# Attention in pairs of key tiles: fewer and wider copies, rope part and mask of the scores in two matmuls

## Chip, cores and metric

One Trainium2 chip, all 8 cores. Each core does one of the 8 batch elements by itself, in fp32 throughout. The time is device microseconds (us) of the slowest core; the median of several runs is quoted. Most products are made in the fp32r form of TensorE, with each operand split into a high part and what is left (low), as high x high + high x low + low x high.

## The reference

```python
def reference(x, ctx_2048, itok_BxS_0_1023, ...):
    x = x + _L0_xattn_ref(_layernorm(x, axis=-1), ctx_2048, itok_BxS_0_1023, ...)
    x = x + _L0_ffn_ref(_layernorm(x, axis=-1), L0_ffn_weight, L0_ffn_bias)
    return x

def _L0_xattn_ref(q, kv, seg_id, W_kvc, W_dq, W_uq, W_qr, W_uk, W_kr, W_uv, W_o):
    kv_c = kv @ W_kvc                      # 750 keys, 256 numbers each
    q_c = q @ W_dq                         # 224 queries, 384 numbers each
    ...                                    # 16 heads of 128, and 64 rope numbers per head
    q_rope = _rope(q_rope, lq)
    k_rope = _rope(kv_c @ W_kr, lk)
    scores = (q_nope . k_nope + q_rope . k_rope) * scale
    good = (k_ids <= seg_id) & (k_ids >= seg_id - 8)
    attn = jax.nn.softmax(jnp.where(good, scores, -1e30), axis=-1)
    out = einsum('bhqk,bkhd->bqhd', attn, v)
    return out.reshape(b, lq, H * HD) @ W_o
```

The second layer is one product with the signs of a 1024x1024 weight, scaled by the mean magnitude of its row, plus a bias. A query looks at 9 keys only, those from `seg_id - 8` to `seg_id`.

## The kernel before

**Stages, in the order of TensorE's queue.** (1) A table with a row for each of the 750 keys: 128 columns of rope key (the 64 numbers twice, fp32), 256 columns of compressed key, high, and 256 of the same, low. (2) The query compression, 48 matmuls. (3) Eight pairs of heads `p`: `query(p, v)` projects, `swap(p)` and VectorE's `rotate(p)` do the rope, `absorb(p)` multiplies the non-rope query by `W_uk`, so that scores can be taken against the compressed keys. (4) Attention. (5) `value(i)`, 8 units of `W_uv`. (6) `project(h)` and the second half of `W_o`, 32 units. (7) Layer norm and the second layer.

**How attention is tiled.** The 224 queries are 32 groups of 7; a group has 7 x 9 = 63 key slots, padded to 64. A tile `t` (16 of them) is 2 groups: 128 key slots, and 2 x 16 heads x 7 = 224 query columns. GpSimd fetches the 128 table rows of a tile by an indirect DMA (`gather(t)`, line 377): tiles 0 to 11 between its weight splits in stage 3, tiles 12 to 15 after line 406.

**One tile through the engines.** TensorE `keys_t(t)` turns the gathered rows into 5 blocks of 128 columns (lines 1090, 1093). ScalarE `keys_high(t)` copies them out of PSUM in two copies, 384 and 256 columns wide (503, 504). VectorE `keys_low(t)` takes the low part of the rope block (798). TensorE `score(t)` has 10 matmuls: the mask, a bf16 product of a mask tile with one-hot query columns (1165), 6 for the compressed keys (1172), and 3 for rope (`three`, 986 to 988, with `heads_split` as operand); ScalarE `scores_copy(t)` copies the two diagonal 64x112 blocks (555); TensorE `turn(t)` transposes them so that queries stand on partitions (1186). For two tiles (a block `n`) together, VectorE does `softmax_max(n)` (864, 866), ScalarE `exp(n)` (546), VectorE `softmax_norm(n)` (874, 876, 878). TensorE `probs_t(t)` transposes back (1194), ScalarE `probs_high(t)` (565) and VectorE `probs_low(t)` (884) split the probabilities, in two 64x112 halves each, TensorE `weighted(t)` makes 6 matmuls with the gathered keys (986 to 988, with `probs_t` as operand), ScalarE `sums_high(t)` (570) and VectorE `sums_low(t)` (890) split their result.

**What sets the order.** Every engine runs its own queue strictly as written; semaphores tie them together. TensorE's loop (1209 to 1227) does for each `t`: `keys_t(t+1)`, `turn(t-1)`, `score(t)`, `probs_t(t-4)`, `weighted(t-5)` (`LAG = 5`). VectorE's loop (892 to 902): `keys_low(t+1)`, then at odd `t` `softmax_norm`, at even `t` `softmax_max`, then `probs_low(t-4)`, `sums_low(t-5)`. ScalarE's is at 577 to 587. `value(0)` waits for the last `sums_low`. `keys_t` has one PSUM buffer, so `keys_t(t+1)` waits for `keys_low(t)`.

**The rope of the queries.** `rotate(p)` (810 to 821) sums into `TMP`, 128 partitions by 224; ScalarE `rotated_high(p)` copies each 64-partition half to its head (510); the low part is taken by VectorE (`rotated_low`, 806) for the first six pairs and half of the last, by GpSimd (403) for the others, which stand in GpSimd's queue behind a wait for the first 12 gathers (397). So both halves of `heads_split` hold other heads' numbers, with zeros opposite, from a memset (357).

## Time and profile before

| | |
|---|---|
| median of 3 runs | 228.44 us (228.1 to 229.46) |
| the profiled execution, its own time | 226.73 us |
| its span, slowest core (core 2) | 224.9 us |
| spans of the 8 cores | 217.0 to 224.9 us |
| busy: TensorE, VectorE, ScalarE, GpSimd | 199.4, 135.7, 120.3, 83.6 us |
| mean granted TensorE clock, core 2 and core 0 | 0.970 and 0.998 of 2.4 GHz |

The span runs from the first to the last instruction of a core; the 1.83 us by which the execution's own time is longer lie outside it. A window view of the profile gives, for a stretch of time, how busy each engine was, how many instructions it ran, and the granted clock of TensorE as a share of 2.4 GHz, 0.50 being 1.2 GHz. A timeline row gives the start, the duration, the engine, the line and the shapes of an instruction, how often it stands there in a row, and in brackets how long its engine had been idle and what ended that.

### The profile page before, as it was taken

The numbers are of one execution on the slowest core, as the hardware profiler recorded it, in microseconds if no ns is written. First come the engines' busy times: TensorE is split into PE (matmuls) and PEld (weight loads), VectorE is DVE, ScalarE is ACT, GpSimd is POOL, SyncE is SP. The second block draws the span as 40 slices with busy tenths as digits, with TensorE's granted clock in tenths as the row PEclk, the third lists the DMA queues.
The fourth block names the chain that finished last, engine by engine and source line by source line (L and its number), as shares of the span: only waits on it lengthen the run. The fifth ranks groups of instructions, "written<-read, shape, count | busy, mean of one in ns | idle before, by whom it ended". The sixth has DMA issues, their size and how long they took to land.

```text
span 224.9 us, 3836 instructions; the slowest of 8 cores (217.0 to 224.9 us)
## 1 busy us (share of the span) xinstructions
PE 199.4 (89%) x1312; PEld 185.8 (83%) x1312; DVE 135.7 (60%) x318; ACT 120.3 (53%) x287; POOL 83.6 (37%) x86
## 2 busy tenths in 40 slices
PE   0499999999999999889999976799999999797993
PEld 0388887999999998779989975799998889695993
DVE  0001678543987768547777787436532559967585
ACT  0221324713675567668888876237669754703360
POOL 9801111106575573599910000004424454901312
PEclk9999999999999999999999996569999999999999
DMA  6999953466999998350342535035899999300004
GB/s 99 291 308 311 328 192 108 123 219 182 270 298 298 302 274 323 105 182 1 98 103 93 180 93 172 17 93 144 238 313 298 325 315 381 142 0 3 0 10 157
DMA packets 20617, 41.55 MB, mean 185 GB/s; under 512 B 2456, under 2 KB 8327, under 8 KB 20598
## 3 DMA queue, kind: packets, MB, share of 16 engines
q1 hardware_dynamic: 16746, 33.23, 47.1%
q0 software_dynamic: 1280, 5.24, 7.4%
q10 hardware_dynamic: 2572, 2.83, 4.2%
q8 instruction: 11, 0.18, 0.3%
q14 instruction: 8, 0.07, 0.1%
HBM read 38.46 MB, written 2.84 MB: 184 GB/s over the span
## 4 chain that ended last, share of the span: by engine, by line
PE 48%; DVE 20%; DMA 17%; ACT 6%; issue 6%; POOL 3%; ACTq 0%; POOLq 0%
PE ps L1043 9%; DMA w_raw<-in_wo 6%; PE ps L1111 6%; PE ps L1245 5%; PE ps L986 4%; PE ps L988 4%; PE ps L1074 4%; PE ps L987 4%; DMA w_raw<-in_uk 4%; DMA split_f<-in_ctx 4%; DMA gathered_split<-key_table,idx 3%; DVE probs_t L884 3%; PE ps L1246 2%; PE ps L1283 2%; DVE split L890 2%
## 5 line engine op out<-in xcount | busy, mean ns | idle before, releaser
L352 POOL TENSOR_TENSOR w_low<-w_raw,w_high 128x512 fp32r<-128x512 f32 x32 | 43.0, 1348 | 80.0 <-ACT w_high L431 79.3
L1245 PE MATMUL ps<-heads_split,w_high 128*128 128x448 f32 x128 | 41.2, 378 | 2.5 <-DVE w_low L637 1.6
L431 ACT ACTIVATE w_high<-w_raw 128x512 fp32r<-128x512 f32 x40 | 25.0, 629 | 19.2 <-DMA w_raw<-in_wo 11.3
L1246 PE MATMUL ps<-heads_split,w_low 128*128 128x224 f32 x128 | 34.0, 266 | 0.0
L1043 PE MATMUL ps<-split_f 128*125 128x256 f32 x96 | 25.9, 412 | 8.8 <-DMA split_f<-in_ctx 8.8
L1245 PEld LDWEIGHTS ps<-heads_split,w_high 128*128 128x128 f32 x128 | 24.0, 188 | 5.8 <-DVE w_low L637 1.9
L1111 PE MATMUL ps<-parts,w_raw 128*128 128x224 f32 x144 | 28.6, 353 | 0.0
L1043 PEld LDWEIGHTS ps<-split_f 128*125 128x125 f32 x96 | 18.4, 204 | 11.5 <-DMA split_f<-in_ctx 8.8
L1111 PEld LDWEIGHTS ps<-parts,w_raw 128*128 128x128 f32 x144 | 26.6, 190 | 0.1
L637 DVE TENSOR_TENSOR w_low<-w_raw,w_high 128x512 fp32r<-128x512 f32 x16 | 15.6, 979 | 16.0 <-ACT w_high L431 15.9
L1246 PEld LDWEIGHTS ps<-heads_split,w_low 128*128 128x128 f32 x128 | 24.4, 191 | 0.0
L377 POOL DMA_INDIRECT gathered_split<-key_table,idx x16 | 15.4, 961 | 3.9 <-issue 3.2
L1283 PE MATMUL ps<-gathered_split,split 128*128 128x224 f32 x128 | 15.1, 277 | 1.2 <-ACT gathered_split L438 1.0
L1283 PEld LDWEIGHTS ps<-gathered_split,split 128*128 128x128 f32 x128 | 14.6, 192 | 1.7 <-issue 1.3
L1172 PE MATMUL ps<-split,parts_split 128*128 128x224 f32 x96 | 14.8, 288 | 0.3 <-DVE split L845 0.3
L373 POOL TENSOR_TENSOR gathered<-parts 125x64 f32<-125x64 f32 x12 | 3.6, 319 | 28.4 <-DVE parts L758 28.4
L768 DVE TENSOR_TENSOR gathered_split<-ps,gathered_split 125x256 fp32r<-125x256 f32 x6 | 2.5, 425 | 18.2 <-ACT gathered_split L473 18.2
L884 DVE TENSOR_TENSOR probs_t<-ps,probs_t 64x112 fp32r<-64x112 f32 x32 | 8.7, 271 | 7.0 <-ACT probs_t L565 6.7
L1172 PEld LDWEIGHTS ps<-split,parts_split 128*128 128x128 f32 x96 | 12.1, 192 | 0.6 <-DVE split L845 0.5
L986 PE MATMUL ps<-probs_t,gathered_split 128*128 128x224 f32 x32 | 10.9, 339 | 1.8 <-DVE probs_t L884 1.8
L986 PE MATMUL ps<-split,w_high 128*128 128x224 f32 x32 | 10.3, 323 | 1.4 <-DVE split L890 1.4
L890 DVE TENSOR_TENSOR split<-ps,split 128x448 fp32r<-128x448 f32 x16 | 9.9, 624 | 2.0 <-ACT split L570 1.6
(162 smaller groups left out, 478.9 us busy)
## 6 DMA issues: line engine op xcount, KB each, us to landing
w_raw<-in_wo SPq DMA_DIRECT2D x32, 256.0 KB
gathered<-in_ffn SPq DMA_DIRECT2D x8, 512.0 KB, 3.8
split_f<-in_ff SPq DMA_DIRECT2D x8, 512.0 KB, 6.9
w_raw<-in_uq SPq DMA_DIRECT2D x16, 192.0 KB
split_f<-in_ctx SPq DMA_DIRECT2D x5, 500.0 KB, 12.0
w_raw<-in_uk SPq DMA_DIRECT2D x8, 256.0 KB
w_raw<-in_uv SPq DMA_DIRECT2D x8, 256.0 KB
w_raw<-in_dq SPq DMA_DIRECT2D x6, 256.0 KB
```

What stands on the lines that cost most here:

```text
L352: pool.tensor_tensor(WLO[:, u % NW, 0:WIDTH[u]], WRAW[:, u % NW, 0:WIDTH[u]], WHI[:, u % NW, 0:WIDTH[u]].bitcast(f32), ALU.subtract).then_ ...
L377: pool.indirect_dma_start(out=G[:, t, :].bitcast(f32), out_offset=None, in_=table, in_offset=bass.IndirectOffsetOnAxis(ap=IDX[:, t:t + 1], ...
L431: act.activation(WHI[:, u % NW, 0:WIDTH[u]], WRAW[:, u % NW, 0:WIDTH[u]], ACT.Copy).then_inc(S["w_hi_act"], 1)
L637: dve.tensor_tensor(WLO[:, u % NW, 0:WIDTH[u]], WRAW[:, u % NW, 0:WIDTH[u]], WHI[:, u % NW, 0:WIDTH[u]].bitcast(f32), ALU.subtract).then_i ...
L884: ins = dve.tensor_tensor(PT[half, t % PTR, 1, :, g, :], PS[half, pt_bank(t), 0:ROWS_S].rearrange("p (h q) -> p h q", q=QG), PT[half, t % ...
L986: pe.matmul(out_, whi, xhi, start=first, stop=False)
L1043: last = pe.matmul(PS[0:CK, 6 + e, 0:KVC], CTX[:, c, CK * k:CK * (k + 1)], KVW[:, k, :], start=(k == 0), stop=(k == KD - 1))
L1111: last = pe.matmul(dst, raw_tile(u, k), QCF[:, k, :], start=(k == 0), stop=(k == KC - 1))
L1172: pe.matmul(dst, KT[:, t % KTR, zk, w, :], queries, start=False, stop=False)
L1245: pe.matmul(out_, whi, x2, start=first, stop=False)
L1246: return pe.matmul(out_[:, 0:N], wlo, x2[:, 0:N], start=False, stop=final)
L1283: return pe.matmul(psn(ff_bank[m]), w, Y[:, k, z, :], start=(k == 0 and z == 0), stop=(k == KD - 1 and z == 1))
```

## The change

- Keys: `keys_t` writes its 5 blocks side by side (`TURNED_KEYS`, banks 0 and 1), and one ScalarE copy of 640 columns takes them out.
- Scores: rope and mask take two matmuls in place of four. `QR_A` holds the high part of a rotated query on partitions 0 to 63 and its low part on 64 to 127; against the rope key, which stands twice, one matmul gives high x (high + low). `QR_B` holds the high part again on 0 to 63 and one-hot rows on 64 to 70; against `KL`, low part of the rope key above the mask, one matmul of 71 rows gives low x high and the mask. The one-hot rows come by a DMA (`hot`, 7 x 3584 numbers) in place of memsets of GpSimd.
- Rope of the queries: `rotate` sums both heads onto partitions 0 to 63 (`TURNED`, two adds of 64x224), ScalarE copies both heads at once into `QR_A` and into `QR_B` (two copies of 64x448), VectorE takes the low part in one operation for every pair. GpSimd has no part in it; its wait for the first 12 gathers, for the rope and for the mask is gone, and `gather(12)` to `gather(15)` follow the last weight split of stage 3.
- Attention goes by blocks of two tiles: `scores_copy`, `turn`, `probs_t`, `probs_high` and `probs_low` take a block at once, with copies of 64x224. Scores go to two PSUM banks in turn. `LAG` is 2 blocks.
- `warm(count, bank)`: matmuls of the identity whose result nobody reads, 5, 16, 10 and 10 of them in the last blocks of attention, 6 and 9 around the mean of the second layer norm.

```diff
+        QR_A, QR_B = (R2R[:, H * N * i:H * N * (i + 1)].rearrange("p (g h q) -> p g h q", g=NGRP, h=H) for i in range(2))
+        LOWER, UPPER, MASKED, K_B = slice(0, R), slice(R, 2 * R), slice(R, R + QG), slice(0, R + QG)
         ATT = R2R[:, :].rearrange("p (h n) -> p h n", h=H)
...
-            pool.memset(MV[:, :], 0.0).then_inc(S["clear"], 1)
...
             pool.memset(PT[:, :, :, :, :, :].rearrange("p b s h g q -> p (b s h g q)").bitcast(f32), 0.0).then_inc(S["pt_clear"], 1)
...
                 split(at("uk", p))
 
-            for t in range(G_EARLY):
-                pool.wait_ge(g_dma[t], 16)
-            for i, q in enumerate(range(PAIRS - 2, PAIRS)):
-                pool.wait_ge(S["qr_hi"], q + 1)
-                for e in range(2 if q < PAIRS - 1 else 1):
-                    half = slice(R * e, R * (e + 1))
-                    turned = QR[half, :, :, 2 * q + e, :]
-                    pool.tensor_tensor(turned[:, 1, :, :], TMP[half, 1, :].rearrange(grouped, q=QG), turned[:, 0, :, :].bitcast(f32),
-                                       ALU.subtract).then_inc(S["qr_lo_pool"], 1)
-                    pool.wait_ge(S["qr_lo_pool"], 2 * i + e + 1)
-            pool.wait_ge(S["mask_ready"], 1)
             for t in range(G_EARLY, NT):
...
-                act.activation(KT[:, t % KTR, 0, :, :], PS[:, 0, 0:KW].rearrange("p (w n) -> p w n", w=1 + KV), ACT.Copy).then_inc(S["kt_hi"], 1)
-                act.activation(KT[:, t % KTR, 1, 1:1 + KV, :], PS[:, 1, 0:KVC].rearrange("p (w n) -> p w n", w=KV), ACT.Copy).then_inc(S["kt_kv_lo"], 1)
+                act.activation(KT[:, t % KTR, 0:1 + 2 * KV, :], TURNED_KEYS, ACT.Copy).then_inc(S["kt_hi"], 1)
...
+                act.activation(QR_A[LOWER, :, 2 * q:2 * q + 2, :], source, ACT.Copy).then_inc(S["qr_hi"], 1)
+                act.activation(QR_B[LOWER, :, 2 * q:2 * q + 2, :], source, ACT.Copy).then_inc(S["qr_b"], 1)
 
...
-                act.wait_ge(S["pt_mm"], t + 1)
+            def probs_high(n):
+                act.wait_ge(S["pt_mm"], n + 1)
                 act.wait_ge(S["pt_clear"], 1)
-                if t >= PTR:
...
                     half = slice(KG * g, KG * (g + 1))
-                    ins = act.activation(PT[half, t % PTR, 0, :, g, :], PS[half, pt_bank(t), 0:ROWS_S].rearrange("p (h q) -> p h q", q=QG), ACT.Copy)
+                    for_pair = PT[half, BT * n % PTR:BT * n % PTR + BT, 0, :, g, :]
+                    ins = act.activation(for_pair, PS[half, 5, 0:BT * ROWS_S].rearrange("p (i h q) -> p i h q", i=BT, q=QG), ACT.Copy)
                 ins.then_inc(S["pt_hi"], 1)
...
+            for n in range(NB):
+                keys_high(BT * n + 1)
+                if n:
+                    exp(n - 1)
+                if n >= LAG:
+                    probs_high(n - LAG)
+                if n < NB - 1:
+                    keys_high(BT * n + 2)
+                scores_copy(n)
+                if n >= LAG:
+                    for t in range(BT * (n - LAG), BT * (n - LAG + 1)):
+                        sums_high(t)
...
+                dve.tensor_tensor(KL[LOWER, t, :], PS[LOWER, 0, 0:128], KT[LOWER, t % KTR, K_ROPE, :].bitcast(f32),
...
+                dve.tensor_tensor(QR_A[UPPER, :, 2 * q:2 * q + 2, :], TURNED[LOWER, q % 2, :, :].rearrange("p e (g q) -> p g e q", q=QG),
+                                  QR_A[LOWER, :, 2 * q:2 * q + 2, :].bitcast(f32), ALU.subtract).then_inc(S["qr_lo"], 1)
...
+                if p >= 2:
+                    dve.wait_ge(S["qr_b"], p - 1)
+                    dve.wait_ge(S["qr_lo"], p - 1)
+                for e in range(2):
+                    half = slice(R * e, R * (e + 1))
+                    ins = dve.tensor_tensor(TURNED[LOWER, p % 2, e, :], TMP[half, 0, :], TMP[half, 1, :], ALU.add)
+                ins.then_inc(S["rope_sum"], 1)
...
+            for n in range(NB):
+                if n:
+                    softmax_max(n - 1)
+                keys_low(BT * n + 1)
+                if n:
+                    softmax_norm(n - 1)
+                if n >= LAG:
+                    probs_low(n - LAG)
+                if n < NB - 1:
+                    keys_low(BT * n + 2)
+                if n >= LAG:
+                    for t in range(BT * (n - LAG), BT * (n - LAG + 1)):
+                        sums_low(t)
+
+            probs_low(NB - 2)
             softmax_max(NB - 1)
-            sums_low(NT - LAG - 1)
-            for t in range(NT - LAG + 1, NT - BT):
-                probs_low(t)
             softmax_norm(NB - 1)
-            sums_low(NT - LAG)
+            for t in range(NT - 2 * BT, NT - BT):
+                sums_low(t)
+            probs_low(NB - 1)
             for t in range(NT - BT, NT):
-                probs_low(t)
-            for t in range(NT - LAG + 1, NT):
...
+
+                for _ in range(count):
+                    pe.matmul(PS[:, bank, 0:128], IDENT_R[:, :], IDENT_R[:, :], start=True, stop=True)
+
...
-                pe.matmul(dst, MV[:, 128 * t:128 * (t + 1)], OH[:, :], start=True, stop=False)
...
+                dst = PS[:, s_bank(n), GPT * ROWS_S * i:GPT * ROWS_S * (i + 1)]
...
+                    pe.wait_ge(S["qr_lo"], PAIRS)
+                    pe.wait_ge(S["qr_b"], PAIRS)
+                    pe.wait_ge(hot_dma, 16)
+                rotated, masked = (z[rows, GPT * t:GPT * (t + 1), :, :].rearrange("p g h q -> p (g h q)")
+                                   for z, rows in ((QR_A, slice(0, 2 * R)), (QR_B, K_B)))
+                pe.matmul(dst, KT[:, t % KTR, K_ROPE, :], rotated, start=False, stop=False)
+                last = pe.matmul(dst, KL[K_B, t, :], masked, start=False, stop=True)
                 last.then_inc(S["s_mm"], 1)
...
+            def turn(n):
+
+                pe.wait_ge(S["s_copy"], n + 1)
+                if n:
+                    pe.wait_ge(S["sm_sub"], n)
+                for i in range(BT):
+                    last = pe.transpose(PS[0:ROWS_S, 3, 128 * i:128 * (i + 1)], ST[:, n % 2, i, :], IDENT)
+                last.then_inc(S["turn_mm"], 1)
+
+            def probs_t(n):
+                pe.wait_ge(S["sm_norm"], n + 1)
+                if n:
+                    pe.wait_ge(S["pt_lo"], n)
+                for i in range(BT):
+                    last = pe.transpose(PS[:, 5, ROWS_S * i:ROWS_S * (i + 1)], SM[0:ROWS_S, n % 2, 128 * i:128 * (i + 1)],
+                                        IDENT[0:ROWS_S, 0:ROWS_S])
+                last.then_inc(S["pt_mm"], 1)
 
...
+            for n in range(NB):
+                keys_t(BT * n + 1)
+                if n:
+                    turn(n - 1)
+                score(BT * n)
+                if n >= LAG:
+                    probs_t(n - LAG)
+                if n < NB - 1:
+                    keys_t(BT * n + 2)
+                score(BT * n + 1)
+                if n >= LAG:
+                    for t in range(BT * (n - LAG), BT * (n - LAG + 1)):
+                        weighted(t)
+            probs_t(NB - 2)
+            warm(5, 0)
+            turn(NB - 1)
+            for t in range(NT - 2 * BT, NT - BT):
+                weighted(t)
+            warm(16, 0)
+            probs_t(NB - 1)
+            warm(10, 0)
+            for t in range(NT - BT, NT):
+                weighted(t)
+            warm(10, 2)
...
             pe.wait_ge(S["x_chain"], 4)
...
+            warm(9, 7)
```

VectorE's queue in attention, before: the rows of two tiles in the middle of the loop.

```order
L864 TENSOR_REDUCE stat<-ps 112x4 [waits turn_mm,pt_mm]
L866 TENSOR_TENSOR parts<-ps,stat 112x256 [waits sm_max]
L884 TENSOR_TENSOR probs_t<-ps,probs_t 64x16x7 [waits pt_hi]
L884 TENSOR_TENSOR probs_t<-ps,probs_t 64x16x7
L890 TENSOR_TENSOR split<-ps,split 128x2x224 [waits cs_hi]
L798 TENSOR_TENSOR parts_split<-ps,parts_split 128x128 [waits kt_hi]
L874 TENSOR_REDUCE stat<-parts 112x4 [waits sm_exp]
L876 RECIPROCAL stat<-stat 112x4 [waits sm_sum]
L878 TENSOR_TENSOR parts<-parts,stat 112x256 [waits sm_rec]
L884 TENSOR_TENSOR probs_t<-ps,probs_t 64x16x7 [waits pt_hi]
L884 TENSOR_TENSOR probs_t<-ps,probs_t 64x16x7
L890 TENSOR_TENSOR split<-ps,split 128x2x224 [waits cs_hi]
```

The same queue with the change, one block of two tiles. Line 841 and 843 are the maximum and the difference, 851 to 855 the normalization, 862 `probs_low`, 779 `keys_low`, 868 `sums_low`.

```order
L841 TENSOR_REDUCE stat<-ps 112x4 [waits turn_mm,pt_mm]
L843 TENSOR_TENSOR parts<-ps,stat 112x256 [waits sm_max]
L779 TENSOR_TENSOR rope_low_mask<-ps,parts_split 64x128 [waits kt_hi]
L851 TENSOR_REDUCE stat<-parts 112x4 [waits sm_exp]
L853 RECIPROCAL stat<-stat 112x4 [waits sm_sum]
L855 TENSOR_TENSOR parts<-parts,stat 112x256 [waits sm_rec]
L862 TENSOR_TENSOR probs_t<-ps,probs_t 64x2x16x7 [waits pt_hi]
L862 TENSOR_TENSOR probs_t<-ps,probs_t 64x2x16x7
L779 TENSOR_TENSOR rope_low_mask<-ps,parts_split 64x128 [waits kt_hi]
L868 TENSOR_TENSOR split<-ps,split 128x2x224 [waits cs_hi] x2
```

Before, `probs_low` and `sums_low` stand once between the difference and the normalization and once behind it; now both `probs_low` halves and both `sums_low` of a block stand behind the normalization of the next block.

TensorE's queue with the change, from `probs_t` of a block to the first `weighted` of the same block, in the middle of the loop (1174 is `probs_t`, 1070 and 1072 `keys_t`, 1149, 1156 and 1157 `score`, 962 `weighted`):

```order
L1174 MATMUL ps<-consts,parts 128x112 [waits pt_lo,sm_norm]
L1174 MATMUL ps<-consts,parts 128x112
L1070 MATMUL ps<-consts,gathered_split 128x128 [waits kt_lo,g_dma8]
L1072 MATMUL ps<-ident_r,gathered_split 128x128 x4
L1149 MATMUL ps<-split,parts_split 128x224 [waits kt_lo]
L1149 MATMUL ps<-split,parts_split 128x224 x5
L1156 MATMUL ps<-heads_split,parts_split 128x224
L1157 MATMUL ps<-heads_split,rope_low_mask 128x224
L962 MATMUL ps<-probs_t,gathered_split 128x224 [waits cs_lo,pt_lo]
```

Before, the `weighted` behind a `probs_t` belonged to the tile ahead of it, whose probabilities had been split a tile earlier:

```order
L1194 MATMUL ps<-consts,parts 128x112 [waits pt_lo,sm_norm]
L986 MATMUL ps<-probs_t,gathered_split 128x224 [waits cs_lo,pt_lo]
L987 MATMUL ps<-probs_t,gathered_split 128x224
L988 MATMUL ps<-probs_t,gathered_split 128x224
L986 MATMUL ps<-probs_t,gathered_split 128x224
L987 MATMUL ps<-probs_t,gathered_split 128x224
L988 MATMUL ps<-probs_t,gathered_split 128x224
L1090 MATMUL ps<-consts,gathered_split 128x128 [waits kt_kv_lo,kt_lo,g_dma10]
```

Now `weighted` takes the two tiles whose `probs_t` stands 17 matmuls ahead of it in the same round of the loop.

## Rows read from the trace of the kernel before

**Rows 1.** Cores: span and mean granted TensorE clock, four of the eight.

```profile
core 0: 217.0 us, clock 0.998
core 1: 220.0 us, clock 1.000
core 2: 224.9 us, clock 0.970
...
core 7: 220.4 us, clock 0.985
```

**Rows 2.** Windows of cores 2 (four), 0 and 7 (one each), with columns.

```profile
core 2: us, PE busy (x) PEld busy (x) DVE busy (x) ACT busy (x) POOL busy (x), PEclk, DMA share, GB/s
102.00:130.00 28.00, 26.88 (x232) 25.51 (x232) 21.39 (x65) 23.84 (x76) 10.60 (x11) 1.00 0.32 95
135.00:140.00 5.00, 3.19 (x17) 2.70 (x15) 3.73 (x12) 3.27 (x10) 0.00 (x0) 0.63 0.57 167
140.00:147.00 7.00, 5.62 (x25) 5.38 (x26) 3.20 (x7) 1.81 (x4) 0.00 (x0) 0.50 0.08 33
...
135.00:140.00 5.00, 3.10 (x24) 2.52 (x23) 4.45 (x13) 3.38 (x9) 0.00 (x0) 1.00 0.66 204
...
86.00:92.70 6.70, 5.34 (x29) 5.18 (x27) 5.07 (x14) 4.06 (x9) 1.28 (x2) 0.62 0.27 87
```

**Rows 3.** Timeline, TensorE: first rope matmul and first value matmul, cores 0, 2, 7.

```profile
91.23 0.37 PE L986 MATMUL ps<-heads_split,parts_split 128*128 128x224 f32 x1 [0.26 <-DVE heads_split L806]
...
140.73 0.35 PE L986 MATMUL ps<-split,w_high 128*128 128x224 f32 x1 [1.38 <-DVE split L890]
...
92.67 0.37 PE L986 MATMUL ps<-heads_split,parts_split 128*128 128x224 f32 x1 [0.28 <-DVE heads_split L806]
...
144.17 0.53 PE L986 MATMUL ps<-split,w_high 128*128 128x224 f32 x1 [1.39 <-DVE split L890]
...
94.82 0.34 PE L986 MATMUL ps<-heads_split,parts_split 128*128 128x224 f32 x1 [0.17 <-POOL heads_split L403]
...
143.84 0.36 PE L986 MATMUL ps<-split,w_high 128*128 128x224 f32 x1 [1.39 <-DVE split L890]
```

**Rows 4.** Timeline of core 2, TensorE: start of keys_t in two tiles.

```profile
110.76 0.30 PE L1090 MATMUL ps<-consts,gathered_split 128*128 128x128 f32 x1
...
113.37 0.28 PE L1090 MATMUL ps<-consts,gathered_split 128*128 128x128 f32 x1
```

**Rows 5.** Timeline of core 2, VectorE, in the middle of attention.

```profile
103.94 0.56 DVE L884 TENSOR_TENSOR probs_t<-ps,probs_t 64x112 fp32r<-64x112 f32 x2 [1.42 <-ACT probs_t L565]
...
113.13 0.41 DVE L864 TENSOR_REDUCE stat<-ps 112x4 f32<-112x256 f32 x1
113.58 0.42 DVE L866 TENSOR_TENSOR parts<-ps,stat 112x256 f32<-112x256 f32 x1
115.06 0.56 DVE L884 TENSOR_TENSOR probs_t<-ps,probs_t 64x112 fp32r<-64x112 f32 x2 [1.06 <-ACT probs_t L565]
...
116.40 0.41 DVE L874 TENSOR_REDUCE stat<-parts 112x4 f32<-112x256 f32 x1
...
117.40 0.55 DVE L884 TENSOR_TENSOR probs_t<-ps,probs_t 64x112 fp32r<-64x112 f32 x2
...
120.65 0.56 DVE L884 TENSOR_TENSOR probs_t<-ps,probs_t 64x112 fp32r<-64x112 f32 x2 [1.06 <-ACT probs_t L565]
```

**Rows 6.** Line 878, VectorE: count, shortest, median and longest, in ns.

```profile
L878 DVE TENSOR_TENSOR parts<-parts,stat x8: 424/427/853, 100.6 to 137.1; 112x256 f32<-112x256 f32 x8
```

**Rows 7.** Timeline of core 0, first and last of 12 weighted matmuls in a run.

```profile
134.49 0.37 PE L986 MATMUL ps<-probs_t,gathered_split 128*128 128x224 f32 x1 [0.76 <-DVE probs_t L884]
...
135.82 0.27 PE L988 MATMUL ps<-probs_t,gathered_split 128*128 128x224 f32 x1
```

**Rows 8.** Groups by form: busy us, mean ns of one, idle before and its releaser.

```profile
L570 ACT ACTIVATE split<-ps 128x448 fp32r<-128x448 f32 x16 | 8.7, 544 | 3.4 <-PE ps L988 3.1
...
L503 ACT ACTIVATE parts_split<-ps 128x384 fp32r<-128x384 f32 x16 | 7.8, 488 | 0.2
...
L546 ACT ACTIVATE parts<-parts 112x256 f32<-112x256 f32 x8 | 3.3, 418 | 2.3 <-DVE parts L866 2.2
...
L890 DVE TENSOR_TENSOR split<-ps,split 128x448 fp32r<-128x448 f32 x16 | 9.9, 624 | 2.0 <-ACT split L570 1.6
...
L819 DVE TENSOR_TENSOR tmp<-ps,consts 128x224 f32<-128x224 f32 x8 | 3.1, 382 | 0.3 <-POOL heads_split L403 0.3
```

216 lines of the change are left out of this document (65 added, 151 removed).

## Prediction

> **What bounds the kernel now.** I read the cores first [rows 1]: the time is that of core 2, at a mean clock of 0.970, while core 1, at full clock, ends 4.9 us sooner. The windows say where [rows 2]: core 2 falls to half clock (1.2 GHz) between 135 and 140 us, in the last tiles of attention, where TensorE ran few matmuls; core 0 keeps 1.00 there with the same queue. Core 7 has a fall of its own earlier, near 86 us. The timeline prices the fall [rows 3]. From the first rope matmul of the scores (call it S) to the first value matmul, core 0 takes 140.73 - 91.23 = 49.5 us, core 2 takes 51.5: 2.0 lost. From there to the end of the span [rows 1] core 0 takes 76.3, core 7 76.6, core 2 80.7: some 4 more. So the fall costs its core about 6 us, and decides the maximum.
>
> Within attention two things limit. TensorE issues without a gap through the first tile of a block: 2.61 us from one `keys_t` to the next [rows 4], so a block of two needs 5.2. A block takes 120.65 - 115.06 = 5.6 [rows 5], since VectorE waits 1.06 us per block for `probs_high`, which stands behind `exp` on ScalarE. Both engines' queues are nearly as full as TensorE's: in 28 us of attention VectorE is busy 21.4 and ScalarE 23.8 [rows 2].
>
> **The change, part by part.** *TensorE's work.* Two matmuls fewer per tile at 0.11 us each (11 steps from 134.49 to 135.82 in 1.33 us, the first longer [rows 7]) take 0.44 from a block's 5.2: its floor is 4.8. *Copies.* The wide copies save ScalarE about 1 us per block (each of four pairs of short copies becomes one pair; 384 columns cost 0.49, 448 cost 0.54 [rows 8], so width is cheap) and VectorE 0.3. If either bound were load alone, a block would take about 5.
>
> *The order.* It is not. `weighted` now takes the block whose `probs_low` stands behind the normalization of the next block, and that block's maximum stands behind the `sums_low` of this one. The two queues close a circle through three engines, and I add it up from the moment `probs_low` releases `weighted`, with 0.03 for each hand-over (an estimate; 113.54 to 113.58 is one such step [rows 5]):
> - 12 matmuls to the end of the last: 135.82 + 0.27 - 134.49 = 1.60, with hand-over 1.63 [rows 7]
> - `sums_high` of the second tile 0.54, total 2.20 [rows 8]
> - `sums_low`, 0.62, of which the maximum behind it overlaps 0.07 (an estimate): 2.78 [rows 8]
> - maximum to difference 0.45, difference 0.42: 3.65 [rows 5]
> - `exp` 0.42 with hand-over: 4.10 [rows 8]
> - normalization, from its first operation to the start of `probs_low` 117.40 - 116.40 = 1.00: 5.13 [rows 5]
> - two `probs_low` of 64x224 in place of 64x112; 224 columns cost 0.38 [rows 8]: 5.9.
>
> So a block takes 5.9 us against 5.6. The other queues fit inside: `turn` is released 2.2 after the start and its result is there at 2.6, before 2.78; `probs_high` follows `exp` and ends near 4.8, before 5.13; `keys_t` of the second tile starts at 3.7 + 0.3 and is done with its scores by 5.6. TensorE then stands idle about 1 us per block, in two pieces. Bounds of a block: 4.8, the matmul floor, and 6.6, if every link of the circle is late by 0.1.
>
> The normalization took 0.43 us in its last operation in most blocks and up to 0.85 in one [rows 6], the long ones where GpSimd was splitting `W_uv`. The Trainium skill (VectorE: DVE Perf Modes, "Two Vector instructions with no wait between them") calls the second SBUF read interface of VectorE shared with GpSimd, so that operations with two SBUF inputs would be the ones that stretch. By the rule two adds and a subtraction of the new rope path stretch too; by the row only the normalization does. My sum takes the row: 0.25 more in the first two full blocks, so 6.15, 6.15, 5.9, 5.9, 5.9, or 30.0 us for the five between the first `weighted` and that of block 5.
>
> *The start of attention*, S to the first release of `weighted`. Before: the first `probs_low` ends at 104.50, 11.8 after S [rows 3, 5]. Now `turn(0)` waits for a copy of both tiles' scores: 2.3 us of keys, scores and waits, 0.9 for the copies, 3.3. The next `turn` needs the maximum, the keys and the scores of block 1 in turn, 4 us more: 7.3. From `turn` through maximum, `exp` and normalization to the end of `probs_low` 3.6: 10.9. Bounds 10 and 11.8.
>
> *The end*, from the release of `weighted` of block 5. Matmuls, `probs_t`, 5 fillers, `turn(7)`; `sums_low` and `probs_low(6)` end at 3.6, maximum to normalization of block 7 at 5.9. But 16 fillers stand ahead of `probs_t(7)`, behind the 12 matmuls of block 6, which end at 5.0; at 0.11 each they hold the queue until 6.9, one us longer than the data. Then two copies and two `probs_low` (8.8), 12 matmuls (10.4), `sums_high` and `sums_low` (11.7). Bounds 10.8 (fillers in time) and 12.5.
>
> Sum: 10.9 + 30.0 + 11.7 = 52.6 us, 3.1 longer than the 49.5 of a core at full clock. Bounds: 10 + 5 x 4.8 + 10.8 = 44.8, and 11.8 + 5 x 6.6 + 12.5 = 57.3.
>
> *The fillers.* In attention's end they close the gaps that stood ahead of the fall at 136 us; the only idle piece left above 1 us is that behind `turn(7)`. In the rest of the loop 42 matmuls in 5.9 us are 7.1 per us, well above the 17 in 5 us where core 2 fell [rows 2]. I take it that no core falls in attention. Around the layer norm they stand in waits for VectorE; nothing gained or lost, at most 0.3 either way.
>
> *Before S.* `rotate` has one add more (0.38 [rows 8]), the rope's copies on ScalarE are wider; in stage 3 VectorE and ScalarE have gaps that hide both, but for the last pair, +0.3. GpSimd's wait for gathers goes; it held core 2 by 0.3 [rows 8], cores 1 and 7 not at all. Net +0.3. The 100 KB of `hot` join the first loads; 0 to +0.4, I take 0, as `pre` shrinks by as much.
>
> **The sum over cores.** After attention nothing changes: 76.3 to 76.9 us. Core 7, whose early fall has another cause, keeps it: S 94.82 + 0.3, + 52.6, + 76.6 = 224.3. A core without any fall: 92.8 + 0.3 + 52.6 + 76.9 = 222.6. With the 1.83 outside the span the execution takes 226.1 or 224.4 us against 226.73. The runs' median, 228.44, is 1.7 above the profiled one. Scaled, the two are 227.8 and 226.1, and I say 227.0, 0.6% below the median. About 1% is what a measurement of this kernel can tell from no change.
>
> **The rivals.**
> 1. *The circle does not close as I drew it*, and TensorE is the bound at 4.8 to 5.2 a block. For it: queues at 76 and 85% load, and both get lighter. Against: each link above is a wait written in the queues. Attention then is 10.9 + 5 x 5.0 + 11.7 = 47.6; 5.0 less than forecast gives 222.0. Faster.
> 2. *The clock falls all the same*, in the block loop, whose matmuls come thinner than before (42 in 5.9 us against 46 in 5.6), or behind `turn(7)`, where TensorE is idle 1.2 us. It decides as soon as one of 8 cores falls: its core then pays the longer attention and the fall, 222.6 + 6 = 228.6 in span, 230.4, scaled 232.1. For it: core 7 shows that one thin stretch is enough [rows 2]. Against: the fillers. Slower.
> 3. *Nothing of it reaches the end*: core 7's early fall, or the loads behind attention, set the time as they did. 228.4.
>
> **How the numbers follow.** Forecast 0.45, spread over 224.5 to 229.5, of which faster 0.12, same 0.28, slower 0.05. Rival 1 0.28, rival 2 0.20, rival 3 0.07. That is faster 0.40, same 0.35, slower 0.25. The range takes in most of rival 1 and of rival 2: 222.0 to 232.0.
>
> **What would show it.** A block of the loop takes 5.9 us, read at the `probs_low` starts; the wait of `sums_low` and of the maximum ends on ScalarE's `sums_high`; TensorE idles about 1 us a block before `weighted` and before `keys_t`; S to the first value matmul is 52 to 53 us on every core; granted clock 1.00 from S to there; TensorE has 16 fillers between `weighted(13)` and a `probs_t(7)` whose data is older by 1 us. The prediction is wrong if a block takes under 5.5 or over 6.3, if a core still shows 0.50 near the end of attention, or if the stretch behind attention is not 76 to 77 us.

## The result and the profile after

The changed kernel takes 237.71 us in the median of 4 runs (235.23 to 250.94), the kernel before 228.95 on the same chip. The ratio is 1.039, with an interval of 1.029 to 1.048: slower, where 227.0 was forecast. The profiled execution took 235.23 us, its slowest core 233.4. Each ratio compares, on one chip, the runs in which no half of the cores was held at a lower clock, so it can differ from the quotient of two medians; on the chip that ran three of the experiments below (told there) cores 0 to 3 were held lower in every run, at a granted clock of 0.81 for long stretches of each profile, and there cores 4 to 7 are compared.

The cores, answering to [rows 1]:

```profile
core 0: 231.1 us, clock 0.970
core 1: 232.5 us, clock 0.978
core 2: 228.6 us, clock 0.985
...
core 5: 233.4 us, clock 0.963
...
core 7: 228.5 us, clock 0.985
```

Every core has lost, not one. Before, two cores stood at 224 and the others between 217 and 220.4; now all stand between 227.5 and 233.4, none at full clock. The windows of core 2 and of core 5 around the start of attention (columns as in [rows 2]) say where the clock went:

```profile
90.00:95.00 5.00, 3.23 (x23) 2.74 (x23) 4.89 (x9) 3.39 (x6) 4.53 (x6) 1.00 1.02 293
95.00:100.00 5.00, 4.03 (x19) 4.03 (x20) 1.48 (x3) 1.16 (x3) 4.84 (x6) 0.53 0.24 95
...
90.00:95.00 5.00, 4.58 (x24) 4.23 (x24) 4.89 (x9) 3.12 (x7) 4.57 (x6) 0.59 1.02 316
95.00:100.00 5.00, 5.00 (x24) 4.83 (x24) 2.11 (x5) 1.98 (x4) 4.84 (x6) 0.50 0.27 86
```

Both cores are at half clock in the second window, and so are the other six for some stretch between 91 and 107. VectorE is busy 4.89 of 5 us ahead of it, and GpSimd over 4.5: this is the last rope pair, and not attention. The timeline of core 2 shows what VectorE did there. The first two rows belong to the seventh pair of heads. Of the others, the adds at 90.86 and the subtraction at 94.33 belong to the eighth, and the low parts of a key tile (779) and of the absorbed queries (822) stand between them. Then come GpSimd's rows, and TensorE's, with the last swap first:

```profile
86.64 0.78 DVE L797 TENSOR_TENSOR turned<-tmp 64x224 f32<-64x224 f32 x2
88.72 0.62 DVE L784 TENSOR_TENSOR heads_split<-turned,heads_split 64x448 fp32r<-64x448 f32 x1
...
90.86 1.52 DVE L797 TENSOR_TENSOR turned<-tmp 64x224 f32<-64x224 f32 x2
92.42 0.28 DVE L779 TENSOR_TENSOR rope_low_mask<-ps,parts_split 64x128 fp32r<-64x128 f32 x1
92.63 1.67 DVE L822 TENSOR_TENSOR split<-ps,split 128x448 fp32r<-128x448 f32 x3
94.33 1.59 DVE L784 TENSOR_TENSOR heads_split<-turned,heads_split 64x448 fp32r<-64x448 f32 x1
...
91.41 0.72 POOL L349 CAST w_high<-w_raw 128x512 fp32r<-128x512 f32 x1
94.17 1.26 POOL L352 TENSOR_TENSOR w_low<-w_raw,w_high 128x512 fp32r<-128x512 f32 x1
...
88.84 0.46 PE L1100 MATMUL ps<-parts_split,perm 128*128 128x224 f32 x2 [0.75 <-issue]
92.85 0.30 PE L1070 MATMUL ps<-consts,gathered_split 128*128 128x128 f32 x1 [1.13 <-DVE rope_low_mask L779]
95.97 0.56 PE L1156 MATMUL ps<-heads_split,parts_split 128*128 128x224 f32 x1 [1.14 <-DVE heads_split L784]
```

The same two adds take 0.78 us and then 1.52, the same subtraction 0.62 and then 1.59. On the eight cores the last pair's adds take 1.51 to 2.07 us and its subtraction 0.93 to 1.59. Between them GpSimd has begun to split `W_uv`: its first CAST stands at 91.41, before the change at 97.34, since its wait for gathers and for the rope is gone. The subtraction starts at 94.33, inside a subtraction of GpSimd that ends at 94.17 + 1.26 = 95.43, and needs 0.49 from there. The operations with one input in PSUM (L779, L822) keep their time beside the same GpSimd work: 0.28 us, and 1.67 for three, as for three of the same shape in the kernel before. The Trainium skill (SBUF — State Buffer, "Who interferes with whom") says that a VectorE instruction with two SBUF inputs contends with a GpSimd instruction that reads SBUF, that the contention is an exclusive lock in which the order of issue decides who waits, and that an instruction with at most one SBUF input does not contend. This trace agrees in both: 1.59 us in place of 0.62 with two SBUF inputs, 0.28 unchanged with one. On this core TensorE waits 1.13 and 1.14 us for these results.

In attention itself, core 3 at full clock: the start of two `weighted`, and what stands between them.

```profile
107.40 0.37 PE L962 MATMUL ps<-probs_t,gathered_split 128*128 128x224 f32 x1 [0.37 <-DVE probs_t L862]
113.36 0.37 PE L962 MATMUL ps<-probs_t,gathered_split 128*128 128x224 f32 x1 [0.36 <-DVE probs_t L862]
...
108.36 1.22 ACT L557 ACTIVATE split<-ps 128x448 fp32r<-128x448 f32 x2 [0.58 <-PE ps L964]
111.06 0.42 ACT L531 ACTIVATE parts<-parts 112x256 f32<-112x256 f32 x1 [0.81 <-DVE parts L843]
...
108.94 1.30 DVE L868 TENSOR_TENSOR split<-ps,split 128x448 fp32r<-128x448 f32 x2 [1.28 <-ACT split L557]
110.15 0.41 DVE L841 TENSOR_REDUCE stat<-ps 112x4 f32<-112x256 f32 x1
110.60 0.42 DVE L843 TENSOR_TENSOR parts<-ps,stat 112x256 f32<-112x256 f32 x1
111.51 0.42 DVE L851 TENSOR_REDUCE stat<-parts 112x4 f32<-112x256 f32 x1 [0.29 <-ACT parts L531]
112.52 0.79 DVE L862 TENSOR_TENSOR probs_t<-ps,probs_t 64x224 fp32r<-64x224 f32 x2
```

A block takes 5.96 us, in the order of the forecast's circle: `weighted`, `sums_high`, `sums_low`, maximum, difference, `exp`, normalization, `probs_low`, `weighted`. The five blocks of the forecast take 5.96 or 5.97 us on every one of the 8 cores. [Rows 5] showed 5.6 before. (Between the `probs_t` of a block and its first `weighted` stand 13 matmuls, 5 of `keys_t` and 8 of `score`, and not 17 as said ahead of the prediction.)

The stretches of the program, in the mean of the 8 cores of a profile, each worked out from the timelines of the cores. S is the first rope matmul of the scores, V the first value matmul, as in the prediction.

| us | to first query matmul | to last swap | to S | to V | to the end | mean span |
|---|---|---|---|---|---|---|
| before | 47.25 | 39.91 | 5.26 | 49.81 | 77.98 | 220.2 |
| with the change | 48.39 | 41.32 | 6.87 | 54.68 | 78.38 | 229.7 |
| e1_split_later | 48.23 | 40.81 | 5.61 | 52.63 | 79.17 | 226.5 |
| e3_no_fillers | 48.18 | 40.10 | 7.05 | 55.46 | 79.84 | 230.6 |
| e4_circle_open | 48.64 | 40.39 | 7.01 | 48.11 | 78.19 | 222.4 |
| e6_wait_and_circle | 48.38 | 40.81 | 5.76 | 47.15 | 78.53 | 220.6 |
| e7_before_fillers | 47.35 | 40.09 | 5.31 | 49.57 | 80.15 | 222.5 |
| e12_mends_8_fillers | 48.00 | 41.05 | 5.79 | 46.50 | 79.60 | 220.9 |

Of the 9.4 us, attention holds 4.9, the last pair 1.6, the rest of stage 3 1.4, the start 1.1 and the end 0.4. The standard error of such a mean over 8 cores is about 0.3 us at the start, 0.3 to 0.5 in stage 3 and 0.7 at the end. So the start and stage 3 are less sure than one profile makes them: e3_no_fillers and e4_circle_open have the same instructions as the changed kernel up to the last swap, and take 40.10 and 40.39 us in stage 3. Over nine profiles with the change in these stages (all but those of the three experiments compared on cores 4 to 7) the first query matmul stands at 48.3 and stage 3 takes 40.8; over the two without it 47.3 and 40.0. That is 1.0 and 0.8 us.

### The profile page after: what moved, and what is told of

Read it like the earlier page. It is cut to its first block, busy times and chain, and to the rows that moved or that the text cites. A ratio compares the mean times of both kernels' runs of the same rounds, so it can differ in the third digit from the quotient of the medians.

```text
span 233.4 us, 3781 instructions; the slowest of 8 cores (227.5 to 233.4 us)
## 1 busy us (share of the span) xinstructions
PE 205.4 (88%) x1336; PEld 190.9 (82%) x1336; DVE 140.0 (60%) x304; ACT 116.3 (50%) x239; POOL 74.7 (32%) x81
## 4 chain that ended last, share of the span: by engine, by line
PE 54%; DVE 20%; DMA 12%; ACT 6%; issue 4%; POOL 1%; ACTq 0%; DVEq 0%
PE ps L1024 9%; PE ps L1228 8%; PE ps L1090 6%; PE ps L962 5%; PE ps L964 4%; PE ps L963 4%; PE ps L1229 4%; DMA key_table<-gathered 3%; DMA w_raw<-in_wo 3%; DMA split_f<-in_ctx 3%; DMA w_raw<-in_uk 2%; DVE probs_t L862 2%; PE ps L1149 2%; PE ps L1269 2%; ACT split L557 2%
## 5 line engine op out<-in xcount | busy, mean ns | idle before, releaser
L1228 PE MATMUL ps<-heads_split,w_high 128*128 128x448 f32 x128 | 42.8, 389 | 4.4 <-DVE w_low L620 2.8
L1229 PE MATMUL ps<-heads_split,w_low 128*128 128x224 f32 x128 | 34.6, 270 | 0.0
L1228 PEld LDWEIGHTS ps<-heads_split,w_high 128*128 128x128 f32 x128 | 24.8, 194 | 8.0 <-DVE w_low L620 3.1
L1229 PEld LDWEIGHTS ps<-heads_split,w_low 128*128 128x128 f32 x128 | 25.2, 197 | 0.0
L620 DVE TENSOR_TENSOR w_low<-w_raw,w_high 128x512 fp32r<-128x512 f32 x16 | 14.3, 899 | 16.6 <-ACT w_high L418 16.5
L1149 PE MATMUL ps<-split,parts_split 128*128 128x224 f32 x96 | 16.6, 315 | 0.4 <-DVE rope_low_mask L779 0.4
L1149 PEld LDWEIGHTS ps<-split,parts_split 128*128 128x128 f32 x96 | 14.3, 222 | 0.7 <-DVE rope_low_mask L779 0.7
L962 PE MATMUL ps<-probs_t,gathered_split 128*128 128x224 f32 x32 | 9.6, 300 | 4.5 <-DVE probs_t L862 4.5
L490 ACT ACTIVATE parts_split<-ps 128x640 fp32r<-128x640 f32 x16 | 11.3, 706 | 3.8 <-PE ps L1072 3.7
L1072 PE MATMUL ps<-ident_r,gathered_split 128*128 128x128 f32 x64 | 12.1, 319 | 0.0
```

The lines of the kernel that those rows point to most:

```text
L620: dve.tensor_tensor(WLO[:, u % NW, 0:WIDTH[u]], WRAW[:, u % NW, 0:WIDTH[u]], WHI[:, u % NW, 0:WIDTH[u]].bitcast(f32), ALU.subtract).then_i ...
L962: pe.matmul(out_, whi, xhi, start=first, stop=False)
L1072: last = pe.matmul(TURNED_KEYS[:, 1 + w, :], G[:, t, HI + 128 * w:HI + 128 * (w + 1)], IDENT_R[:, :], start=True, stop=True)
L1149: pe.matmul(dst, KT[:, t % KTR, (K_LO if zk else K_HI) + w - 1, :], queries, start=(zk == zq == 0 and w == 1), stop=False)
L1228: pe.matmul(out_, whi, x2, start=first, stop=False)
L1229: return pe.matmul(out_[:, 0:N], wlo, x2[:, 0:N], start=False, stop=final)
```

## The experiments

**GpSimd's split later.**

```diff
             for t in range(G_EARLY, NT):
                 gather(t)
+            pool.wait_ge(S["qr_lo"], PAIRS)
             split(len(UNITS))
```

> The changed kernel with one wait more: GpSimd starts splitting W_uv only when the low part of the last rotated query stands. Theory A (the removed wait kept GpSimd away from VectorE's last rope work; without it that work stretches, TensorE starves and every core drops to half clock before attention): the last swap to the first rope matmul of the scores takes 5.0 to 5.5 us in place of 6.7 to 7.1, at least half of the cores keep the granted clock at 1.00 from 90 to 105 us, the first value matmul stands 2 to 4 us earlier relative to the last swap, and the time falls by 3 to 5 us, to 231 to 233. Theory B (VectorE is full in stage 3 because of the rope edit itself, whatever GpSimd does): from the last swap to the first rope matmul 6.3 or more, every core still at 0.50, time within 1 us of the changed kernel's 235 to 238.

231.84 us in the median of 4, ratio 1.020 (1.011 to 1.028). Last swap to S falls from 6.87 to 5.61 us in the mean, a little above the 5.0 to 5.5 expected. Core 2 of its profile, VectorE and GpSimd:

```profile
89.90 0.79 DVE L798 TENSOR_TENSOR turned<-tmp 64x224 f32<-64x224 f32 x2
92.62 0.62 DVE L785 TENSOR_TENSOR heads_split<-turned,heads_split 64x448 fp32r<-64x448 f32 x1
...
93.30 0.61 POOL L349 CAST w_high<-w_raw 128x512 fp32r<-128x512 f32 x1 [2.86 <-DVE heads_split L785]
```

The adds and the subtraction are back at 0.79 and 0.62. The clock fell between 90 and 105 us on 2 of 8 cores, and on none for longer than 3.4 us, against 8 of 8 for 3.4 to 13.7. S to V is 52.60 to 52.66 us on every core: the forecast's 52.6. Theory A holds, B falls. What the removed wait let loose is 1.9% of the time before, from 1.039 to 1.020; the two intervals only just part.

**Another order in attention.** On TensorE, ScalarE and VectorE, in the loop over blocks:

```diff
+                if n >= LAG:
+                    probs_t(n - LAG)
                 if n:
                     turn(n - 1)
                 score(BT * n)
-                if n >= LAG:
-                    probs_t(n - LAG)
...
+                if n >= LAG:
+                    probs_high(n - LAG)
                 if n:
                     exp(n - 1)
-                if n >= LAG:
-                    probs_high(n - LAG)
...
+                keys_low(BT * n + 1)
                 if n:
                     softmax_max(n - 1)
-                keys_low(BT * n + 1)
+                if n >= LAG:
+                    probs_low(n - LAG)
                 if n:
                     softmax_norm(n - 1)
-                if n >= LAG:
-                    probs_low(n - LAG)
```

> The changed kernel with another order in attention alone: probs_t of block n-2 ahead of turn of block n-1 on TensorE, its high part ahead of exp on ScalarE, its low part ahead of the normalization of block n-1 on VectorE, and keys_low of the odd tile ahead of the maximum. Theory C (the circle through weighted, sums_low, maximum, exp, normalization and probs_low sets the 5.96 us of a block): a block takes 4.9 to 5.2 us, five of them 4 us less, and the time falls by 3.5 to 5 us. Rival: the length of a block is set by something else (a PSUM buffer, a copy queue) and stays above 5.7.

230.1 us, ratio 1.009 (1.000 to 1.019), 0.029 less than that of the change as it stands, and more than was expected: S to V is 6.6 us shorter, of which the five blocks of the loop account for 5.7. The start of two `weighted` on core 3, and VectorE between them:

```profile
115.73 0.30 PE L962 MATMUL ps<-probs_t,gathered_split 128*128 128x224 f32 x1
120.56 0.30 PE L962 MATMUL ps<-probs_t,gathered_split 128*128 128x224 f32 x1
...
119.31 0.42 DVE L843 TENSOR_TENSOR parts<-ps,stat 112x256 f32<-112x256 f32 x1
119.65 0.79 DVE L862 TENSOR_TENSOR probs_t<-ps,probs_t 64x224 fp32r<-64x224 f32 x2
120.47 0.42 DVE L851 TENSOR_REDUCE stat<-parts 112x4 f32<-112x256 f32 x1
```

A block takes 4.83 us, and `weighted` no longer waits: `probs_low` ends at 120.44, before TensorE comes to it. That is the forecast's matmul floor of 4.8. Theory C holds, and the circle is closed by positions in queues, not by work: four places changed, `probs_t`, `probs_high`, `probs_low` and one `keys_low`, and not an instruction less is executed. Which of the four are needed was not tried one by one.

**Without the fillers of attention.**

```diff
-            warm(5, 0)
...
-            warm(16, 0)
...
-            warm(10, 0)
...
-            warm(10, 2)
```

> The changed kernel without the 41 filler matmuls of the last blocks of attention (the 15 in the second layer norm stay). My forecast's view: the fillers hold the clock at the end of attention and cost 0.9 us there, as 16 of them stand ahead of a product whose data is ready; without them the stretch from the release of the products of block 5 to the first value matmul takes 10.8 to 11.1 us in place of 11.9 on cores at full clock, and on some of the cores the clock falls to 0.50 between 140 and 155 us, for a loss of 4 to 6 us there. Rival: the fillers do nothing for the clock; no core falls there, and the kernel gets 0.5 to 1.2 us faster.

236.38 us, ratio 1.036 (1.025 to 1.048), not to be told from the change as it stands. Windows of core 2 without the fillers:

```profile
145.00:150.00 5.00, 2.90 (x12) 2.63 (x12) 1.65 (x4) 1.45 (x3) 0.00 (x0) 0.50 0.04 16
150.00:155.00 5.00, 4.47 (x24) 4.50 (x25) 1.23 (x4) 1.07 (x3) 0.00 (x0) 0.59 0.10 25
```

The same of the change as it stands:

```profile
145.00:150.00 5.00, 4.36 (x38) 4.07 (x37) 2.46 (x6) 1.83 (x4) 0.00 (x0) 1.00 0.18 72
150.00:155.00 5.00, 4.74 (x40) 4.77 (x41) 2.07 (x6) 1.99 (x6) 0.00 (x0) 1.00 0.20 61
```

Without them the clock fell at 139 to 146 us on all 8 cores, with them on one, at 137. The one core with them, core 6, fell at 136.9, and its first filler stands at 139.63, so no core fell once they ran. The mean clock of the cores over the runs behind the ratios says the same, 0.953 without and 0.977 with. So they do hold the clock. From the last but one `weighted` pair to the last it takes 4.80 us without them, at half clock, and 5.24 with them. S to V is 0.8 longer without, and the rest 1.5, for which the half clock up to 153 to 158 us is the likely part; and yet the time is no longer. What the fall is worth in the time is not settled by this run.

**Fillers at the start of attention.** 10 matmuls of the identity into bank 4 behind `absorb(7)`, and 10 in `score(0)` ahead of the wait for the rope:

```diff
+                else:
+                    warm(10, 4)
...
                 if t == 0:
+                    warm(10, 4)
                     pe.wait_ge(S["qr_lo"], PAIRS)
```

> The changed kernel with 20 more fillers, 10 ahead of the wait for the keys of tile 1 and 10 ahead of the first rope matmul of the scores, where TensorE stands idle 1.1 us each. Theory D (the fall to half clock near 95 us comes from these gaps and costs by itself): the clock stays 1.00 from 90 to 105 us on most cores, the first rope matmul stands where it was or up to 0.3 later, the first value matmul 2 us earlier relative to it (52.6 in place of 54.6), time 1.5 to 2.5 us less. Rival: the fall has begun before these fillers, in the gaps ahead of the last swap and absorb; clock and time as in the changed kernel, or 0.5 us slower.

239.89 us, ratio 1.046 (1.032 to 1.060). Five cores show no fall between 88 and 106 us, where none was without one before, and S to the first `weighted` fell from 12.8 to 11.5 in the mean; but the last swap to S takes 7.12 at the least, against 6.72, and 7.62 against 6.87 in the mean. Part of that mean is core 3 with 9.84: there the clock fell at 90.2, ahead of the fillers, and each ten of them took 2.25 us in place of 1.23. The other seven cores take 7.31. The clock part of theory D holds on five cores, the time part does not: on most cores the fillers outlast the wait in which they stand, and the way to S gets longer.

**The one-hot rows fetched later**, in the third pair of heads:

```diff
-            pool.dma_start(R2R[MASKED, H * N:2 * H * N], hot.bitcast(f32r)).then_inc(hot_dma, 16)
...
+                if p == 2:
+                    pool.dma_start(R2R[MASKED, H * N:2 * H * N], hot.bitcast(f32r)).then_inc(hot_dma, 16)
```

> The changed kernel with one DMA issued later: the one-hot rows (98 KB) are fetched in the third pair of heads and not at the start. Theory F (they delay the first loads): the first matmul of the query projections stands at 47.3 us in the mean of the cores, as before the change, in place of 48.4, and the time falls by about 1 us. Rival: the start moves for another reason or by chance from core to core; the mean stays at 48.2 to 48.6, time the same.

235.11 us, ratio 1.036 (1.025 to 1.047); the first query matmul at 48.34 in the mean of the cores, as with the change. Theory F falls.

**Both mends together**: the wait of e1_split_later and the order of e4_circle_open.

> The changed kernel with both mends: GpSimd's split of W_uv waits for the last rotated query, and the order in attention is that in which a block took 4.83 us. Sum of what the two gave alone: last swap to first rope matmul 5.4 us, from there to the first value matmul 52.6 - 5 x 1.13 - 0.1 = 46.9 at full clock on nearly all cores; 237.7 us less 1.9% and 2.9% is 226.3, or 1.0% under the kernel before. If the weight loads behind attention are what sets the end, part of it is lost there: the stretch from the first value matmul to the end grows from 78 to 80 us or more, and the time is that of the kernel before.

225.86 us in the median of 6, ratio 0.990 (0.980 to 1.0005). S to V is 46.9 us on 7 of 8 cores, as summed. The time is 4.7% under the change as it stands (0.990 by 1.039), and not clearly under the kernel before.

**Fillers in the kernel before**, in its four waits at the end of attention:

```diff
+            warm(6, 1)
             for n in range(NB - 2, NB):
                 for t in range(BT * n, BT * (n + 1)):
                     probs_t(t)
                 if n == NB - 2:
                     weighted(NT - LAG)
+                    warm(6, 1)
+                else:
+                    warm(9, 0)
                 for t in range(BT * n, BT * (n + 1)):
                     weighted(t)
+            warm(11, 0)
```

> The kernel before with 32 fillers in the four waits of TensorE at the end of attention (6, 6, 9 and 11) and nothing else. Theory G (fillers hold the clock where cores 2 and 4 fell): no core shows 0.50 between 130 and 155 us, from the first rope matmul to the first value matmul 49 to 50 us on all cores, the slowest core 2 to 4 us sooner, time 1 to 1.5% less. Rival: a core that falls there is made up for by another that is late for its weights; same time.

227.65 us, ratio 1.002 (0.993 to 1.010): the same time. No core fell at the end of attention. But cores 0, 1, 5 and 6 fell near 190 us. Core 6, which set the time with 227.0, and who waited there:

```profile
185.00:190.00 5.00, 4.56 (x28) 3.91 (x27) 3.99 (x5) 3.37 (x6) 2.14 (x2) 1.00 1.01 337
190.00:195.00 5.00, 2.19 (x7) 2.06 (x8) 5.00 (x5) 3.68 (x6) 3.67 (x3) 0.68 0.29 111
...
ACT w_high L431 <- DMA w_raw<-in_wo: 6.5, 4, 2.8
...
PE ps L1255 <- DVE w_low L637: 3.3, 1, 3.3
```

The DMA engines are full until 190 us, the last tiles of `W_o` come late through ScalarE and VectorE, TensorE stands still for 3.3 us and then runs at half clock. Cores 0, 1 and 5 show the same wait, of 3.3, 3.3 and 2.9 us. Theory G holds for the clock where the fillers stand and falls for the time, as the rival has it. That the loads of `W_o` set the end is read from these waits; no run changed them.

**Both mends and the late one-hot rows.**

> The two mends and the late fetch of the one-hot rows together. If theory F holds, 1 us less than the run with the two mends; else the same as it.

226.63 us in the median of 8, ratio 1.002 (0.992 to 1.011). Nothing gained over e6_wait_and_circle, which agrees with e2_hot_later.

**The memset put back.**

```diff
+            pool.memset(R2R[:, :].bitcast(f32), 0.0).then_inc(S["clear"], 1)
+            pool.wait_ge(S["clear"], 1)
             pool.dma_start(R2R[MASKED, H * N:2 * H * N], hot.bitcast(f32r)).then_inc(hot_dma, 16)
...
+                act.wait_ge(S["clear"], 1)
                 act.wait_ge(S["rope_sum"], q + 1)
```

> The changed kernel with the memset of the rotated queries (128 x 7168, 6 us of GpSimd) put back at the start, ahead of the fetch of the one-hot rows. What it is to settle: in four profiles with the change the first query matmul stands at 48.2 to 48.6 us in the mean of the cores, in two without it at 47.3, and TensorE's clock first reaches full at 13.2 to 13.7 us against 11.7; the late fetch of the one-hot rows did not bring it back. Theory H (it is the missing work of GpSimd at the start): first query matmul at 47.3 to 47.6, clock at full by 12 us, time 1 us less. Rival: nothing of it moves, 48.0 or more, 13 us or more; the cause is in the loads.

This and the next two kernels ran on the chip named above (the kernel before took 235.25 us there). On cores 4 to 7 the first query matmul stands at 48.14 us in the mean, as the rival has it, but their clock is first full at 11.8, as theory H has it. The four cores spread from 46.4 to 49.1 us. In e10_mends_memset, which has the memset too, the same cores show 48.47 and 13.0; in e11_third_add, without it, 49.00 and 13.1. The full microsecond of theory H did not come back; whether a part of it did, these runs do not settle.

**One add more in each `rotate`.**

```diff
+                dve.tensor_tensor(TURNED[UPPER, p % 2, 0, :], TMP[UPPER, 0, :], TMP[UPPER, 1, :], ALU.add)
                 for e in range(2):
```

> The changed kernel with one more add of 64x224 on VectorE in every rotate (0.39 us, its result unused). Theory I (VectorE's longer rope stands on the path in stage 3: 0.9 us between the first and the last swap): from the first to the last swap 1 to 2.5 us more than the 37.4 of the other runs of the changed kernel, from the last swap to the first rope matmul 0.3 more, time 1.5 to 3 us more. Rival: the added work fits in VectorE's gaps of stage 3; 37.4 stays within 0.4, and only the last pair pays, time up 0.5 us or less.

Cores 4 to 7 took 231.7 us in the mean of 6 runs, against 230.5 with the memset alone. In the profiles the first to the last swap takes 38.40 us on these cores. That is 1.0 over the 37.4 of the expectation and over the 37.36 of the same cores in e10_mends_memset, but under the 39.03 with the memset alone, where cores 4 and 5 had a granted clock of 0.81 from 74 to 89 us (the other two, 6 and 7, take 38.9). So the seven adds ahead of the last swap, 2.7 us of work, cost between nothing and 1 us: theory I is neither shown nor refuted for stage 3. The last pair is clear: the last swap to S takes 8.25 against 6.72, that is 1.5 us for an add of 0.39. The add pushes the others deeper into GpSimd's split; core 5:

```profile
91.83 0.70 DVE L795 TENSOR_TENSOR turned<-tmp 64x224 f32<-64x224 f32 x1
92.55 2.08 DVE L798 TENSOR_TENSOR turned<-tmp 64x224 f32<-64x224 f32 x2
```

**The mends, the memset and 8 fillers in place of 16** (`warm(8, 0)` ahead of `probs_t` of the last block).

> The run with the two mends (split of W_uv behind the last rotated query, order of attention with 4.83 us a block), and with it the memset at the start and 8 fillers in place of 16 ahead of probs_t of the last block. If theory H holds and as the fillers cost 0.44 us there: 1 to 1.5 us less than the two mends alone, a ratio of 0.985 to the kernel before; if not, 0.99 as before.

Cores 4 to 7 took 220.4 us in the mean of 8 runs, the kernel before 223.0 on the same four in 11 runs, 1.2% less. The whole chip's time has no verdict there.

**The same without the memset.**

> The run with the two mends and 8 fillers in place of 16 ahead of probs_t of the last block, without the memset. Removing all fillers shortened the last step of attention by 0.44 us, and 8 fillers end before the data is ready: from the first rope matmul to the first value matmul 46.5 us at full clock in place of 46.9, no core at half clock between 130 and 150 us. Time: 0.4 us less than the two mends (0.990), so 0.985 to 0.99 of the kernel before, and the interval below 1. Rival: the core that is late for the weights of W_o decides as often as before and hides it; 0.99 to 1.00.

225.56 us in the median of 12 runs, ratio 0.999 (0.994 to 1.004). S to V is 46.24 to 46.27 us on six cores, two thirds of a microsecond less than with 16 fillers; the last step takes 4.58 us, against 5.24. Core 0 fell at 136.8, where no fall was expected. The time is that of the kernel before; the rival holds. In the profile, attention is 3.3 us shorter than before the change, and the table shows where that goes: 0.75 at the start, 1.1 in stage 3, 0.5 in the last pair, and 1.6 behind attention. There 5 of 8 cores fell between 187 and 191 us, and on each of them TensorE waits 2.2 to 3.3 us for VectorE's low part of a tile of `W_o`, as e7_before_fillers shows it. A profile is one execution: over the runs behind the ratio the cores take 219.8 us in the mean, against 220.8 in the kernel before on the same chip. So the mean core did gain 1.0 us, and the time, which is that of the slowest core, did not show it: 225.4 against 225.6 in the mean of those runs.

## Why the prediction was wrong

**The block of the loop: right.** 5.9 us were forecast and 5.96 measured, by the circle as drawn, and opening the circle gave the matmul floor of 4.83 against 4.8. Rival 1, a block at 4.8 to 5.2 from the change alone, fell.

**Attention at full clock: right in its sum.** Start, five blocks and end were forecast at 10.9 + 30.0 + 11.7 = 52.6. With GpSimd's split out of the way they are 10.9 + 29.8 + 11.9 = 52.6 on all 8 cores of e1_split_later. The 0.25 put on each of the first two blocks did not come. The cost put on the 16 fillers was 1 us; over 8 of them it is 0.66.

**Before S, net +0.3: this step failed.** It is +4.2 in the mean of the cores, 96.6 against 92.4. The working let GpSimd's wait go as a gain ("it held core 2 by 0.3") and never asked what GpSimd does with the time: it begins the split of `W_uv` 6 us earlier, over the last rope work of VectorE. The prediction had the rule of the Trainium skill on the second SBUF read interface (VectorE: DVE Perf Modes, "Two Vector instructions with no wait between them"), with the sentence that two adds and a subtraction of the new path stretch too, and took the row instead, in which, it says, only the normalization does. That reading was wrong. The trace of before has the very operation, the low part of the rotated queries (806), stretched beside GpSimd's weight splits in stage 3. Core 2, VectorE and GpSimd, and all 13 of core 5 (shortest, median and longest in ns):

```profile
57.04 1.02 DVE L806 TENSOR_TENSOR heads_split<-tmp,heads_split 64x224 fp32r<-64x224 f32 x2
...
56.14 1.27 POOL L352 TENSOR_TENSOR w_low<-w_raw,w_high 128x512 fp32r<-128x512 f32 x1 [1.17 <-ACT w_high L431]
...
L806 DVE TENSOR_TENSOR heads_split<-tmp,heads_split x13: 384/389/1934, 54.1 to 90.4; 64x224 fp32r<-64x224 f32 x13
```

Two of them take 1.02 us in place of 0.78 on core 2. On seven cores one took 0.61 to 0.63 in place of 0.39, on core 5 one took 1.93. One group of rows that shows a stretched operation does not show that the others are spared. The working also has GpSimd's wait hold cores 1 and 7 "not at all"; in the trace of before GpSimd's last subtraction released S on five cores, these two among them (the third pair of rows of [rows 3]), after 0.17 to 0.65 us of idle TensorE.

The removed wait is 1.3 us of the way from the last swap to S (e1_split_later). The other 2.5, 1.1 at the start and 1.4 in stage 3 (1.0 and 0.8 over all profiles), is a cost that the forecast did not have. Theory F fell, H and I were tried on four cores each and neither accounts for it; it stays open. In the profiles the first matmuls run at half clock for longer, 18 of them 6.19 us on core 3 of the changed kernel:

```profile
8.93 6.19 PE L1024 MATMUL ps<-split_f 128*125 128x256 f32 x18 [2.04 <-DMA split_f<-in_ctx]
```

In the kernel before, the same on the same core took 5.54:

```profile
9.01 5.54 PE L1043 MATMUL ps<-split_f 128*125 128x256 f32 x18 [2.23 <-DMA split_f<-in_ctx]
```

Why the clock rises later there no run shows.

**Granted clock 1.00 from S on: this failed too.** The fillers hold the clock at the end of attention as forecast. But the stretch ahead of S became thin, and on all 8 cores the clock fell, between 5.9 us ahead of S and 1.4 behind it: 12.8 us to the first `weighted` in place of 10.9. Rival 2 had the clock fall all the same, in the loop or behind `turn(7)`, at 232.1; it fell in the loop on core 6 alone, and at a third place, around S, on all cores.

**The fall of core 2, worth 6 us on the maximum: mis-sized.** That was the one gain in the sum. In e7_before_fillers the falls at the end of attention are gone, and the time is the same within 1%: other cores, which wait for `W_o`, are just as late. The stretch behind V was taken at 76.3 to 76.9, from the cores that had the least; in the mean it was 78.0 before, and the slowest core has 81.7 after the change.

In numbers, for the slowest core: S at 96.6 and not 93.1, attention 55.0 and not 52.6, the rest 81.7 and not 76.9. These are 3.5, 2.4 and 4.8 us over the 222.6 of a core without a fall, which is 233.3.

## What to carry to other kernels

When a wait is removed, list what stands behind it in that queue, and lay each of these instructions over what other engines do at the earlier time; here two GpSimd waits (2.90 and 2.50 us on core 2), priced at the 0.3 us by which they had held VectorE, were what kept 15 us of splits (8 times a CAST of 0.6 and a subtraction of 1.3) off VectorE's last rope work. Add up a circle through several in-order queues link by link before and after a re-blocking: the same instructions took 5.96 or 4.83 us a block by the place of four of them. And where the time is that of the slowest of 8 cores, a stall of one core is worth only the distance to the next late core.
